# Pairwise products, joined feature sums, units of 8 and 8 and three extra matmuls in a recommender kernel

## The edit

- `products` takes two samples at once: 64 columns of weights against 68 moving columns, into one of two groups of 64 partitions. The tile `tx` is laid out in pairs for it (two times 32 features, then x and a one for each). The products of one sample with the other are computed too and not used.
- The output of a half unit goes to a bank of its own (`p_z[h]`), so `stage_products` works by half units; it does two copies for each, 36 in all for 9 before. `merge` works on both halves of every pair, and `place_slots` reads the half that belongs to its sample.
- `sum_features` uses the rows of both streams as one set of 128 weight columns: one matmul for two.
- The last two units have 8 and 8 samples a stream for 10 and 6.
- `hold_clock`, three matmuls of 256 columns whose output is not used, stand ahead of the last layer 1.
- The programs of TensorE, ScalarE and VectorE are written in another order; the last part of TensorE's is shown.

```diff
@@ -36,7 +36,7 @@
 PERIOD = 13
 PERIOD_S = PERIOD * P // NF
 
-UNIT_SIZES = (16, 16, 16, 16, 16, 16, 16, 10, 6)
+UNIT_SIZES = (16, 16, 16, 16, 16, 16, 16, 8, 8)
...
@@ -181,9 +181,9 @@
         csq = [sb(f"csq{h}", [P, US, PROJ]) for h in range(2)]
         cvar = [sb(f"cvar{h}", [P, US]) for h in range(2)]
         crstd = [sb(f"crstd{h}", [P, US]) for h in range(2)]
-        tx = [sb(f"tx{i}", [P, STREAMS * US, TW]) for i in range(2)]
-
-        zst = sb("zst", [P, B // GS, TW])
+        tx = [sb(f"tx{i}", [P, US, 2 * TW]) for i in range(2)]
+
+        zst = sb("zst", [P, B // GS, 2, TW])
         zs = sb("zs", [P, PLACE, B])
         lst = [sb(f"lst{n}", [P, 6]) for n in range(BLOCKS)]
...
@@ -406,12 +406,10 @@
                     if a <= b:
                         todo.append((t, s0, a, b))
                 for n, (t, s0, a, b) in enumerate(todo):
-                    for h in range(STREAMS):
-                        last = pe.matmul(
-                            p_u[D * h:D * h + D, (a - FROM[k]) * PROJ:(b + 1 - FROM[k]) * PROJ],
-                            rows_n[:, t, h, :],
-                            mix[:, t % PERIOD, a - s0:b + 1 - s0, :].rearrange("p a b -> p (a b)"),
-                            start=(n == 0), stop=(n == len(todo) - 1), skip_group_check=True)
+                    last = pe.matmul(p_u[:, (a - FROM[k]) * PROJ:(b + 1 - FROM[k]) * PROJ],
+                                     rows_n[:, t, :, :].rearrange("p a d -> p (a d)"),
+                                     mix[:, t % PERIOD, a - s0:b + 1 - s0, :].rearrange("p a b -> p (a b)"),
+                                     start=(n == 0), stop=(n == len(todo) - 1), skip_group_check=True)
                 last.then_inc(s_u_in, 1)
 
             def project(k, h):
@@ -430,13 +428,13 @@
                 n = 2 * k + h
                 pe.wait_ge(s_t, n + 1)
                 pe.wait_ge(s_x, k + 1)
-                need(pe, s_zst, k - 1)
+                need(pe, s_zst, n - 1)
                 size = UNIT_SIZES[k]
-                for i in range(size * h, size * h + size):
-                    g, b = i // GS, i % GS
-                    sample = tx[k % 2][:, i, :]
-                    last = pe.matmul(p_z[k % 2][PROJ * b:PROJ * b + PROJ, g * TW:(g + 1) * TW], sample[:, 0:PROJ],
-                                     sample, start=True, stop=True)
+                for i in range(0, size, 2):
+                    at, half = i // GS * 2 * TW, i % GS // 2 * 2 * PROJ
+                    pair = tx[k % 2][:, (size * h + i) // 2, :]
+                    last = pe.matmul(p_z[h][half:half + 2 * PROJ, at:at + 2 * TW], pair[:, 0:2 * PROJ],
+                                     pair, start=True, stop=True)
                 last.then_inc(s_z_in, 1)
 
             def interaction_out(n, m=None):
...
@@ -550,6 +548,12 @@
                                      h1[LAST][:, j, :], start=(j == 0), stop=(j == H1 // P - 1), skip_group_check=True)
                 if half == 1:
                     last.then_inc(s_h2_in[LAST], 1)
+
+            def hold_clock(i):
+
+                if i == 0:
+                    pe.wait_ge(s_zst, 2 * UNITS)
+                pe.matmul(p_z[0][:, 0:256], ident, denseT[:, 0, :], start=True, stop=True)
 
             def layer3(g):
                 size = group_samples(g)[1]
...
             sum_features(5)
-            join_var(1)
-            products(4, 0)
+            transpose_z(1)
             project(5, 0)
             project(5, 1)
             products(4, 1)
             transpose_rows(7)
-            transpose_z(1)
+            seed_first()
             row_gram(7)
+            layer1(0, 0)
             products(5, 0)
+            transpose_rows(8)
+            layer1(0, 1)
+            row_gram(8)
             products(5, 1)
-            seed_first()
-            transpose_rows(8)
-            layer1(0, 0)
 
             sum_features(6)
-            row_gram(8)
-            layer1(0, 1)
             transpose_rows(9)
...
@@ -691,35 +695,38 @@
             sum_features(7)
             layer2_first(0)
             row_gram(10)
+            products(6, 0)
+            project(7, 0)
             layer2_first(1)
-            project(7, 0)
-            products(6, 0)
+            products(6, 1)
             project(7, 1)
+            layer3(0)
 
             sum_features(8)
-            layer3(0)
-            products(6, 1)
+            products(7, 0)
             interaction_out(2, 0)
             project(8, 0)
+            project(8, 1)
             interaction_out(2, 1)
-            project(8, 1)
+            products(7, 1)
             interaction_out(2, 2)
-            products(7, 0)
             interaction_out(2, 3)
-            products(7, 1)
+            products(8, 0)
             interaction_out(2, 4)
-            products(8, 0)
             products(8, 1)
             join_var(2)
             interaction_out(3)
             interaction_out(4)
             join_var(3)
             transpose_z(2)
+            hold_clock(0)
             join_var(4)
             transpose_z(3)
             seed_last(0)
+            seed_last(1)
             transpose_z(4)
-            seed_last(1)
+            hold_clock(1)
+            hold_clock(2)
             layer1(1, 0)
             layer1(1, 1)
             layer1(1, 2)
...
@@ -756,7 +763,8 @@
                     act.wait_ge(s_xT, 2)
                 need(act, s_z_in, 2 * k - 2)
                 first, size = STREAMS * FROM[k], STREAMS * UNIT_SIZES[k]
-                act.activation(tx[k % 2][:, 0:size, PROJ], xT[:, first:first + size], ACT.Copy).then_inc(s_x, 1)
+                act.activation(tx[k % 2][:, 0:size // 2, 2 * PROJ:].rearrange("p n (a w) -> p n a w", a=2)[:, :, :, 0],
+                               xT[:, first:first + size].rearrange("p (n a) -> p n a", a=2), ACT.Copy).then_inc(s_x, 1)
...
-            def stage_products(k):
-                act.wait_ge(s_z_in, 2 * k + 2)
-                lo, hi = STREAMS * FROM[k] // GS, STREAMS * FROM[k + 1] // GS
-                act.activation(zst[:, lo:hi, :].rearrange("p g w -> p (g w)"), p_z[k % 2][:, 0:(hi - lo) * TW],
-                               ACT.Copy).then_inc(s_zst, 1)
+            def stage_products(k, h):
+                size = UNIT_SIZES[k]
+                lo = (STREAMS * FROM[k] + size * h) // GS
+                act.wait_ge(s_z_in, 2 * k + h + 1)
+                src = p_z[h][:, 0:size // 2 * TW].rearrange("p (g w) -> p g w", w=2 * TW)
+                act.activation(zst[:, lo:lo + size // GS, :, 0:PROJ],
+                               src[:, :, 0:2 * PROJ].rearrange("p g (a w) -> p g a w", a=2), ACT.Copy)
+                act.activation(zst[:, lo:lo + size // GS, :, PROJ:TW],
+                               src[:, :, 2 * PROJ:].rearrange("p g (a w) -> p g a w", a=2), ACT.Copy).then_inc(s_zst, 1)
...
@@ -1062,20 +1083,22 @@
                 dve.wait_ge(s_crstd, n + 1)
                 need(dve, s_z_in, n - 3)
                 size = UNIT_SIZES[k]
-                dve.tensor_tensor(tx[k % 2][:, size * h:size * h + size, 0:PROJ],
-                                  p_c[h][:, 0:size * PROJ].rearrange("p (s c) -> p s c", c=PROJ),
-                                  crstd[h][:, 0:size].unsqueeze(2).to_broadcast([P, size, PROJ]), ALU.mult).then_inc(s_t, 1)
+                half = size // 2
+                dve.tensor_tensor(tx[k % 2][:, half * h:half * h + half, 0:2 * PROJ].rearrange("p n (a w) -> p n a w", a=2),
+                                  p_c[h][:, 0:size * PROJ].rearrange("p (n a w) -> p n a w", a=2, w=PROJ),
+                                  crstd[h][:, 0:size].rearrange("p (n a) -> p n a", a=2).unsqueeze(3).to_broadcast(
+                                      [P, half, 2, PROJ]), ALU.mult).then_inc(s_t, 1)
 
             def merge(n):
 
                 first, size, _, _ = block_shape(n)
-                groups = zst[:, first // GS:(first + size) // GS, :]
-                dve.wait_ge(s_zst, BLOCK_UNITS[n][1])
+                groups = zst[:, first // GS:(first + size) // GS, :, :].rearrange("p g a w -> p (g a) w")
+                dve.wait_ge(s_zst, 2 * BLOCK_UNITS[n][1])
                 if n == 0:
                     dve.wait_ge(s_wlin, 16 * N_WL)
                 dve.memset(carrier[:, n:n + 1], 0.0)
                 dve.copy_predicated(groups[:, :, SLOTS:PROJ],
-                                    lower[:].unsqueeze(1).to_broadcast([P, size // GS, SLOTS]),
+                                    lower[:].unsqueeze(1).to_broadcast([P, 2 * size // GS, SLOTS]),
                                     groups[:, :, 0:SLOTS]).then_inc(s_mrg, 1)
 
             def place_slots(n, b):
```

More of the change, by code:

```diff
@@ L606, in _ @@
             fold_bsi(0)
+            row_gram(1)
             fold_bsi(1)
-            row_gram(1)
             fold_bsi(2)
+            sum_features(0)
             fold_bsi(3)
-            sum_features(0)
+            project(0, 0)
             fold_bsi(4)
             transpose_rows(2)
-            project(0, 0)
```

(178 more changed lines are left out.)

12 lines of the change are left out of this document (6 added, 6 removed).

## The computation

```python
def layer_norm(x, g, b):
    m = jnp.mean(x, axis=-1, keepdims=True)
    v = jnp.mean(jnp.square(x - m), axis=-1, keepdims=True)
    return (x - m) * jax.lax.rsqrt(v + EPS) * g + b
x = layer_norm(dense_t @ Wd.T, gd, bd)                              # 2048 x 128
y = layer_norm(jnp.einsum('bnd,ed->bne', sparse_t, Ws), gs, bs)     # 26 gathered rows of 64 a sample
y = jnp.einsum('bne,pn->bep', y, Wsi)                               # 26 features to 32
y = jnp.swapaxes(layer_norm(y, gsi, bsi), 1, 2)
T = jnp.concatenate([x[:, None, :], y], axis=1)                     # 33 x 128 a sample
Z = jnp.einsum('bnd,bmd->bnm', T, T)
out = layer_norm(Z[:, TRIL_I, TRIL_J] @ Wl.T, gl, bl)               # 528 to 512, of which 384 are kept
h = jnp.concatenate([out * mask, dense_t], axis=1)
h = jnp.maximum(h @ W_top1 + b_top1, 0.0)                           # 512
h = jnp.maximum(h @ W_top2 + b_top2, 0.0)                           # 256
return h @ W_top3
```

## Where the time went without the edit

| what | value |
|---|---|
| three runs | 131.02, 132.02, 132.09 us; median 132.02 us |
| the profiled execution | 130.2 us, span of its slowest core (core 1) 128.4 us |
| spans of the 8 cores | 126.5, 128.4, 123.9, 126.1, 122.1, 122.3, 122.6, 124.2 us |
| mean granted TensorE clock of the cores | 0.946, 0.934, 0.959, 0.973, 0.958, 0.930, 0.930, 0.904 |
| busy on core 1 | TensorE 94.5, VectorE 74.3, ScalarE 62.2, GpSimd 81.2 us |
| 256 products (512 records) | 9.6 us of TensorE |
| 66 feature sum matmuls (132 records) | 11.9 us of TensorE |
| 9 copies of products out of PSUM | 3.3 us of ScalarE |

### Its profile

One profiled execution on the slowest core, in us unless ns is written; L12 is line 12 of the kernel. 1 busy time (PEld: TensorE's weight loads), 2 busy tenths in 40 slices (PEclk: granted clock), 3 DMA queues, 4 the chain that ended last, 5 costly groups with the idle time before them and its releaser, 6 DMA issues.

```text
span 128.4 us, 2824 instructions; the slowest of 8 cores (122.1 to 128.4 us)
## 1 busy us (share of the span) xinstructions
PE 94.5 (74%) x1053; PEld 58.3 (45%) x1053; DVE 74.3 (58%) x202; ACT 62.2 (48%) x171; POOL 81.2 (63%) x119
## 2 busy tenths in 40 slices
PE   0037169988369588759839377999699999968693
PEld 0025015334224466436517152554477775456591
DVE  0489789553834460789406591584796887586011
ACT  3100231046964613897228157524977777386411
POOL 4278898888899988888888888889400001430000
PEclk9999999999977999999995555899999999999999
DMA  3932661112922611111111111001100000000000
GB/s 83 210 103 27 195 253 20 20 20 30 373 65 24 183 26 20 20 20 20 25 21 20 26 20 20 18 16 18 20 5 0 8 3 0 5 5 0 0 0 0
DMA packets 2975, 6.24 MB, mean 49 GB/s; under 512 B 1233, under 2 KB 1490, under 8 KB 2706
## 3 DMA queue, kind: packets, MB, share of 16 engines
q1 hardware_dynamic: 866, 3.60, 8.7%
q0 software_dynamic: 1664, 1.71, 7.2%
q10 hardware_dynamic: 432, 0.76, 2.2%
HBM read 6.06 MB, written 0.00 MB: 47 GB/s over the span
## 4 chain that ended last, share of the span: by engine, by line
PE 46%; POOL 15%; ACT 14%; issue 10%; DMA 5%; another core or an unknown queue 4%; DVE 4%; ACTq 0%; DVEq 0%; POOLq 0%
PE p_c L426 11%; POOL rows L350 11%; PE p_m L462 7%; PE p_u L410 6%; POOL spacer L357 4%; PE p_z L438 3%; PE p_rt L383 3%; DMA ids_sb<-ids_in 3%; PE p_q L393 3%; ACT zs L791 3%; PE p_m L495 2%; PE p_m L525 2%; DMA rows<-table_in,idx 2%; ACT wl L850 2%
## 5 line engine op out<-in xcount | busy, mean ns | idle before, releaser
L350 POOL DMA_INDIRECT rows<-table_in,idx x52 | 51.1, 982 | 12.6 <-issue 8.7
L357 POOL MEMSET spacer<- 128x512 f32 x48 | 26.0, 541 | 0.1
L426 PE MATMUL p_c<-usb,wcg 128*128 128x512 f32 (+2 forms) x36 | 20.1, 651 | 1.8 <-ACT usb L752 1.1
L1058 DVE TENSOR_REDUCE cvar<-csq 128x16 f32<-128x512 f32 (+2 forms) x18 | 11.1, 624 | 10.3 <-ACT csq L766 6.4
L1065 DVE TENSOR_TENSOR tx<-p_c,crstd 128x512 f32<-128x512 f32 (+2 forms) x18 | 11.1, 628 | 8.5 <-ACT crstd L774 5.6
L372 POOL COPY zs<-zst 32x40 f32<-32x40 f32 (+1 forms) x12 | 3.0, 250 | 20.3 <-DVE zst L1077 19.7
L410 PE MATMUL p_u<-mix,rows_n 128*64 128x192 f32 (+4 forms) x132 | 11.9, 317 | 5.4 <-DVE rows_n L1049 5.1
L766 ACT ACTIVATE csq<-p_c 128x512 f32<-128x512 f32 (+2 forms) x18 | 9.8, 547 | 8.3 <-PE p_c L426 7.5
L410 PEld LDWEIGHTS p_u<-mix,rows_n 128*64 128x64 f32 x132 | 8.5, 147 | 10.2 <-DVE rows_n L1049 7.7
L752 ACT ACTIVATE usb<-p_u 64x512 f32<-64x512 f32 (+2 forms) x18 | 9.8, 543 | 4.8 <-PE p_u L410 2.7
L393 PE MATMUL p_q<-gram,rowsT 128*128 128x128 f32 x52 | 9.8, 327 | 2.9 <-ACT rowsT L739 2.9
(11 more groups left out here) (136 smaller groups left out, 141.7 us busy)
## 6 DMA issues: line engine op xcount, KB each, us to landing
wl<-wl_in SPq DMA_DIRECT2D x1, 1280.0 KB
w<-w_in SPq DMA_DIRECT2D x1, 1280.0 KB
rows<-table_in,idx POOLq DMA_INDIRECT x52
w<-w_in SPq DMA_DIRECT2D x1, 512.0 KB
dense_pack<-dense_pack_in SPq DMA_DIRECT2D x1, 384.0 KB
rows_pack<-rows_pack_in ACTq DMA_DIRECT2D x1, 256.0 KB, 3.6
mix_pack<-mix_pack_in ACTq DMA_DIRECT2D x1, 247.0 KB
small_pack<-small_pack_in ACTq DMA_DIRECT2D x1, 238.5 KB
```

Of the source, the lines that this page charges most:

```text
L350: pool.indirect_dma_start(rows[:, t, h, :], None, A["table"], bass.IndirectOffsetOnAxis(ap=idx[:, n:n + 1], axis=0),).then_inc(s_landed[c] ...
L357: pool.memset(spacer[:], 0.0).then_inc(s_space, 1)
L426: pe.matmul(p_c[h][:, 0:w], wcg[:], usb[h][:, 0:w], start=True, stop=True).then_inc(s_c_in, 1)
L1058: dve.tensor_reduce(cvar[h][:, 0:size], csq[h][:, 0:size], AX.X, ALU.add).then_inc(s_cvar, 1)
```

## On the chip

The kernel now needs 4.7% less time.

The changed kernel took 124.62 us (median of 124.06 to 129.56) where the kernel before took 132.09 us in the runs beside it (median of 131.02 to 138.32): a ratio of 0.953, 95% interval 0.948 to 0.958.

A forecast was written before the change was run, and what follows sets the result against it. TensorE was taken as the limit once the gathers end near 90 us. Parts adding 0.5 to 1 us, against 2 us back from the new order, gave about 1 us less: 131.0 us, between 127.5 and 134.2.

The forecast's parts named there:

- half as many product matmuls save nothing: Products on TensorE: pairs stream 68 columns in only two places, about 0.46 us for 0.39; last seven half units lose 0.5 us.
- The forecast of about 1 us less: Whole kernel: parts cost +0.5 to +1 us, the new order returns 2 us; sum about 1 us less, 131.0 us.
- ScalarE's wait of 3.7 us ahead of one reciprocal root: ScalarE stood 3.7 us there; the new order spares half of this and the half clock's cost, 2 us back.
- some 3 us that the half clock cost: TensorE at granted clock 0.50 from 70 to 80 us; about 3 us, counted in the 2 us the order returns.
- TensorE is the limit behind the gathers: After gathers end near 90 us, TensorE bounds the kernel: 8.98 and 9.81 us busy of the next two 10 us stretches.
- The joined feature sums: Feature sums on TensorE: 1.0 us a unit for 1.18, about 0.5 us less over the last three units.
- The staging: ScalarE copies, 36 smaller for 9, and a merge of twice the elements: mostly hidden, about 0.5 us added at the end.
- The three extra matmuls: Matmuls of 256 columns on TensorE, some 0.43 us each; two or all fall into waits for ScalarE.
- The rival: ScalarE's 27 extra operations hold up TensorE from 90 to 112 us, half clock stays: 134 us; any slower end given 0.31.

## Review

### Why the prediction was wrong

The main cause of the measured 7.5 us is that the products have half as many TensorE instructions. Before, 16 samples were 32 matmul records, sent in 0.39 us, and on the four cores of one die TensorE stopped for about 0.5 us inside such stretches, waiting for nothing that the profile shows: 2.5 us in all on core 3, none on core 4, which ended 4.0 us earlier with the same program. On these cores the signals behind the products came late too: ScalarE took up the reciprocal root behind 64 products 1.2 to 2.7 us after the matmul that it waited for, and on the other die 0.1 us or less after it. The metric is the slowest of eight cores, so it was a core of that die.

Two runs show the cause. With every product of two samples split into two instructions, at 0.61 us for 16 samples where pairs took 0.62, the changed kernel took 133.45 us, with holes in the products of one die, which ended 4.1 us behind the other. With half the product instructions, each made wider, the kernel before took 125.97 us in its old order, where it took 131.90 us itself, a ratio of 0.969; the dies were 0.2 us apart, and the root started 0.04 us after its matmul on every core. So the count by itself brings 3.1% (2.1 to 4.0%) of the 4.7%.

Point by point:

- That half as many product matmuls save nothing was the step that failed. It priced a product by the columns that stream, and by that price it was right in kind: 16 samples went from 0.39 to 0.62 us, where 0.46 us was forecast. But the price of the instructions themselves, when many follow close on each other, stood in no row of the sum. The columns lost some 0.2 us for each of 14 full half units, and the kernel became 7.5 us faster all the same.
- The prediction read the slowest core alone. That its span was 6.3 us longer than that of core 4, with one program and no exchange between them, stood in the table of the profile before. The question what core 1 has that core 4 has not would have led to the holes in the products. The forecast of about 1 us less fits the die without holes (122.5 us before, 121.6 us for the faster die after), though not by the terms that it was added up from.
- ScalarE's wait of 3.7 us ahead of one reciprocal root and some 3 us that the half clock cost were put down to the order, and 2 us of them were expected back from the new one. That was misread. In the same old order the wait was 0.7 us on core 4 before, and 0.6 us on core 1 with half the product instructions: it went with the count. The low clock was in part core 1's own: from 70 to 80 us core 1 had a granted clock of 0.50 and core 4 one of 0.75 before, and cores 0 and 4 had 0.84 and 0.70 after. What the new order is worth by itself stays open: with the products split nothing of the gain was left (133.45 us), and the old order under the new instructions (130.02 us) had a wait for the staging of 4.0 us that neither kernel has.
- That TensorE is the limit behind the gathers held in the main: it was 9.62 us busy of the ten from 90 us after, and 8.64 us from 100 us. With 5.0 us more of matmuls, one behind every half unit's products, the changed kernel took 132.21 us.
- The joined feature sums were to take 1.0 us a unit and took 1.30 us, more than the 1.18 us of the two apart. With the sums apart again the changed kernel took 125.49 us, a difference that the intervals do not resolve.
- The staging (36 smaller copies, the larger at 384 and 181 ns, for nine, of which seven took 392 ns, and a merge of 808 ns for 480) was to add 0.5 us at the end. It cost what was expected or more, and all but 0.2 us of it was hidden: from the start of the last product to the end core 0 took 16.2 us after (105.1 to 121.3), and core 1 took 16.0 us before at the same full clock (112.4 to 128.4).
- The three extra matmuls were priced at 0.43 us each and mostly hidden. Without them the kernel took 124.86 us, so they change nothing that can be measured. The clock behind the last product, 0.83 over ten microseconds on core 0 before and 1.00 after, holds without them too. That end took 17.2 us on core 4 before (104.9 to 122.1) and 16.2 us on core 0 after, and still 17.2 us on core 0 of the kernel before with half its product instructions, so about 1 us of the rest of the gain lies there; which part of the change keeps the clock up was not isolated.
- The rival, that ScalarE's added operations hold up TensorE, did not come: TensorE of core 0 was 9.62 us busy of the ten from 90 us.

What stays open is what a hole and a late signal wait for, and why they take the cores of one die. The late signals are not all gone: in the changed kernel ScalarE's first copy of products still began 0.7 to 2.0 us behind them on cores 4 to 7, and 0.2 us on cores 0 to 3. The die went with the chip: on each of three chips the kernel before had the same slower die in all of its seven executions, cores 4 to 7 on one and cores 0 to 3 on the two others. Nor is it shown that the holes would be there without the recording of a trace, as the die with the holes is also the one whose traces hold fewer semaphore records. But that lack alone does not make a die slow: with half the product instructions cores 0 to 3 still held fewer (1355 to 1476 a core, for 1680 to 1722), and the dies ended together.

### What to carry to other kernels

Where the cores of one program end several microseconds apart, compare the timeline of the slowest with that of the fastest before pricing a change on either. Many small matmuls close behind each other can have a price of their own beside their columns: here half as many wider ones made the kernel 3% faster by themselves, although 16 samples took longer with them. And a bank or a buffer that is split into finer pieces wants the order of all engines written anew.

### What the hardware showed

- With 128 tiny matmuls ahead of the first weights, the cores of one die ran at full pace for some 200 records (5.29 us for 206 single-column records on core 1) and then mostly 1 to 5 at a time, often one group every 0.74 us; the cores of the other die stopped once, for 2.04 us on core 5. In stretches of 64 product records, at 12.2 ns a record (0.39 us for 32), the hole came after 41 to 53 records.
- On the die with the holes, a signal from TensorE right behind 64 products reached ScalarE 1.2 to 2.7 us after the end of the matmul that gave it, and 0.1 us or less after it on the other die.
- The single-column records followed each other at 25.7 ns at most (206 in 5.29 us, the length of the last included). The Trainium skill, "TensorE: Matmul & The Clock Gate", in the section "Wait — 56ns, not 53.3ns?", says that "Start-to-start never drops below ≈25 ns however small N is"; for these matmuls, all in one place of the array, this trace agrees. For products spread over four places the trace shows 12.2 ns a record (0.39 us for 32), less than that, and there the measurement decides.
- A 128-wide matmul of 72 columns behind a half unit's 64-wide products cost 0.28 us of TensorE, where the two records of a projection of 512 columns took 0.86 us.
